# Feed-forward one slot sooner, q summed from its bank, rotation ahead of the sum of squares, and TensorE's 128-row work first

**Trace summary.** One profiled execution on the slowest core, in us unless ns is written; L12 is line 12 of the kernel. 1 busy time (PEld: TensorE's weight loads), 2 busy tenths in 40 slices (PEclk: granted clock), 3 DMA queues, 4 the chain that ended last, 5 costly groups with the idle time before them and its releaser, 6 DMA issues.

```text
span 640.8 us, 18120 instructions; the slowest of 8 cores (633.5 to 640.8 us)
## 1 busy us (share of the span) xinstructions
PE 597.0 (93%) x6240; PEld 444.3 (69%) x6240; DVE 511.0 (80%) x1954; ACT 508.5 (79%) x1685; POOL 507.1 (79%) x642
## 2 busy tenths in 40 slices
PE   5647889999999999999999999999999999999984
PEld 4424667777777777777777777777767777777763
DVE  2376879888889888899788899788889788888745
ACT  1315878988998988998989988989988889988851
POOL 1028989899789898889899889798989797989611
PEclk9858999999999999999999999999999999999985
DMA  7621131341122351221241312251211321212100
GB/s 163 158 75 36 46 84 51 70 140 49 41 73 52 71 149 39 69 58 48 69 142 51 76 39 52 72 150 38 77 48 40 72 51 38 52 38 52 38 13 22
DMA packets 60239, 43.34 MB, mean 68 GB/s; under 512 B 16118, under 2 KB 59252, under 8 KB 60148
## 3 DMA queue, kind: packets, MB, share of 16 engines
q1 hardware_dynamic: 60148, 42.18, 25.5%
HBM read 18.23 MB, written 0.33 MB: 29 GB/s over the span
## 4 chain that ended last, share of the span: by engine, by line
PE 78%; DVE 6%; ACT 4%; SPq 4%; DMA 4%; issue 2%; POOL 1%; POOLq 0%; ACTq 0%
PE bank L882 28%; PE bank L1032 10%; PE bank L997 8%; PE bank L1018 7%; PE bank L983 7%; PE bank L970 7%; PE bank L911 7%; DMA scales<-in_k_scale 3%; PE bank L933 2%; DVE rot_memory L612 2%; SPq L319 2%; ACT probs L813 2%; ACT square L767 1%; DVE sumsq L547 1%; PE bank L896 1%
## 5 line engine op out<-in xcount | busy, mean ns | idle before, releaser
L882 PE MATMUL bank<-wqkv,X 128*128 128x512 f32 x480 | 217.8, 536 | 15.4 <-DVE rot_memory L612 12.1
L677 POOL TENSOR_TENSOR rnorm<-sumsq,half_neg 128x8 f32<-128x8 f32 x120 | 205.0, 1708 | 0.0
L813 ACT ACTIVATE probs<-scores,rowmin 128x96 f32<-128x96 f32 x480 | 173.4, 370 | 0.7 <-DVE rowmin L569 0.5
L612 DVE TENSOR_TENSOR rot_memory<-bank,tables 128x512 f32<-128x512 f32 x240 | 153.8, 682 | 0.9
L653 POOL TENSOR_TENSOR probs<-probs,rsum 128x384 f32<-128x384 f32 x120 | 101.1, 842 | 49.4 <-DVE rsum L552 47.3
L767 ACT ACTIVATE square<-bank 128x512 f32<-128x512 f32 x120 | 71.7, 598 | 67.3 <-PE bank L882 67.1
L569 DVE CUSTOM_DVE_ANT_0 scores<-bank,masks,rnorm 128x96 f32<-128x96 f32 x480 | 120.5, 306 | 1.6 <-PE bank L997 1.6
L547 DVE TENSOR_REDUCE sumsq<-square 128x8 f32<-128x512 f32 x120 | 82.2, 685 | 41.8 <-ACT square L767 39.8
L882 PEld LDWEIGHTS bank<-wqkv,X 128*128 128x128 f32 x480 | 74.4, 191 | 41.8 <-issue 14.6
L668 POOL TENSOR_TENSOR rot_memory<-rot_memory 128x256 f32<-128x256 f32 x120 | 89.3, 744 | 13.7 <-DVE rot_memory L612 13.7
L813 ACT ACTIVATION_READ_ACCUMULATOR probs<-scores,rowmin 128x1 f32 x480 | 93.9, 196 | 0.0
(11 more groups left out here) (91 smaller groups left out, 757.0 us busy)
## 6 DMA issues: line engine op xcount, KB each, us to landing
vs_memory<-raw_memory SPq DMA_DIRECT2D x120, 96.0 KB, 2.1
wqkv<-in_Wqkv SPq DMA_DIRECT2D x24, 384.0 KB, 6.0
vs_memory<-raw_memory SPq DMA_DIRECT2D x120, 64.0 KB, 2.0
wo<-in_Wo SPq DMA_DIRECT2D x6, 512.0 KB, 5.4
vs_memory<-raw_memory SPq DMA_DIRECT2D x96, 32.0 KB, 1.9
w<-in_W SPq DMA_DIRECT2D x6, 341.0 KB
w<-in_W SPq DMA_DIRECT2D x6, 128.0 KB
vs_memory<-no_keys SPq DMA_DIRECT2D x24, 32.0 KB, 1.9
```

Source lines behind the costliest of these rows:

```text
L612: last = dve.tensor_tensor(rot[:, r, :, side * QH:(side + 1) * QH, :], heads[:, side, None, :, :].broadcast_to([P, 2, QH, DH]), tab[:, sid ...
L677: pool.tensor_tensor(rnorm[:, u % NORM_RING, :], sumsq[:, r, 1, :], half_neg[:, 0:2 * QH], ALU.pow).then_inc(rnorm_done, 1)
L813: last = act.activation(probs[:, u % PROB_RING, h, :], scores[:, u % SCORE_RING, h, :], ACT.Exp, bias=rowmin[:, u % SCORE_RING, h:h + 1], ...
L882: return pe.matmul(dst, X[:, WIN + t * P:WIN + (t + 1) * P], wqkv[:, l % 2, j, columns].rearrange("p a n -> p (a n)"), start=True, stop=True)
```

**Old kernel.**

- time, median of 2 runs: 648.25 us (639.77 and 656.72)
- profiled execution, its own time: 642.58 us
- its span on the slowest core: 640.8 us (cores 633.5 to 640.8)
- granted TensorE clock, by core: 0.966 to 0.972
- TensorE busy: 597.0 us, 93%
- VectorE busy: 511.0 us, 80%
- ScalarE busy: 508.5 us, 79%
- GpSimd busy: 507.1 us, 79%
- chain of waits, share on TensorE: 78%
- chain of waits, share on VectorE: 6%

**Reference program.**

```python
x = x + layernorm(linear_attention(layernorm(x)))        # once, at the start
z = layernorm(x)
for i in range(6):                                       # DEPTH
    z = attn_layer(shift_tokens(z), Wqkv[i], q_scale[i], k_scale[i], Wo[i]) + z
    z = ffn_layer(shift_tokens(z), ln_g[i], ln_b[i], W1[i], b1[i], W2[i], b2[i]) + z
x = x + layernorm(z)

def attn_layer(x, Wqkv, qs, ksc, Wo):                    # 16 heads of 64, window 32
    q, k, v = split(x @ Wqkv)                            # x: 1024 x 128, each 1024 x 1024
    q = l2norm(q) * qs;  k = l2norm(k) * ksc
    q = q * cos * scale + rotate_half(q) * sin * scale
    k = k * cos / scale + rotate_half(k) * sin / scale
    sim = masked(8 * q @ k.T)                            # own window and the one before
    return merge(softmax(sim) @ v) @ Wo

def ffn_layer(x, g, b, W1, b1, W2, b2):                  # hidden 341
    a, gate = split(layernorm(x, g, b) @ W1 + b1)
    return a * gelu(gate) @ W2 + b2
```

**Modification.** The sum Y is written by VectorE in the slot of its product (7 behind the unit) and no more in the next one, and every chunk of the feed-forward begins one slot sooner. q's sine part goes to SBUF, its cosine part stays in the bank, and their sum is read from the bank in the same slot; k's two parts are written as before. VectorE now rotates first, then writes Y, then does the residual, the sum of squares and the floor (1e-24), which was GpSimd's. The square has two buffers. The projection waits for q's sum, not for the rotation. On TensorE, the output product, the feed-forward's up products and v's projection come ahead of the scores, whose products are of 64 rows.

```diff
--- before.py
+++ after.py
@@ -51,7 +51,7 @@
 WINDOW_SLOTS = (3, 2, 3, 2, 2)
 
 K_LAG, V_LAG, QT_LAG, S_LAG, MIN_LAG, EXP_LAG, RSUM_LAG, PROBS_LAG, PT_LAG, O_LAG, OT_LAG, Y_LAG, YW_LAG = (
-    1, 2, 2, 3, 4, 4, 5, 5, 6, 6, 7, 7, 8)
+    1, 2, 2, 3, 4, 4, 5, 5, 6, 6, 7, 7, 7)
 RAW_RING, V_RING, ROT_RING, NORM_RING, SCORE_RING, PROB_RING, PT_RING, O_RING = 6, 5, 3, 5, 2, 3, 2, 2
 COPY_TURNS = 3
 
@@ -153,7 +153,7 @@
 
 
         masks = sb("masks", [P, TILES, GK])
-        square = sb("square", [P, 2 * QH, DH])
+        square = sb("square", [P, 2, 2 * QH, DH])
         sumsq = sb("sumsq", [P, ROT_RING, 2, 2 * QH])
         rnorm = sb("rnorm", [P, NORM_RING, 2 * QH])
         rot = rot_memory[:].rearrange("p (r c h d) -> p r c h d", r=ROT_RING, c=2, h=2 * QH)
@@ -198,6 +198,7 @@
             "proj_done v_done qkT_done s_done pT_done o_done y_done")
         square_done, v_kept, qk_kept, exp_done, o_kept, pT_kept = sems(
             "square_done v_kept qk_kept exp_done o_kept pT_kept")
+        q_parts_done = sem("q_parts_done")
         rot_done, qsum_done, ssq_done, min_done, rsum_done, y_written = sems(
             "rot_done qsum_done ssq_done min_done rsum_done y_written")
         floor_done, rnorm_done, ksum_done, kscale_done, probs_done = sems(
@@ -544,7 +545,31 @@
 
                     r = u % ROT_RING
                     dve.wait_ge(square_done, u + 1)
-                    dve.tensor_reduce(sumsq[:, r, 0, :], square[:], AX.X, ALU.add).then_inc(ssq_done, 1)
+                    dve.tensor_reduce(sumsq[:, r, 0, :], square[:, u % 2], AX.X, ALU.add).then_inc(ssq_done, 1)
+
+            def rotate(u):
+                l, t, j = parts(u)
+                r = u % ROT_RING
+                dve.wait_ge(square_done, u + 1)
+
+                if t == 0:
+                    dve.wait_ge(tables_set, (l + 1) * TILES)
+                tab = tables[:, l % 2, t]
+                heads = QK_PS[:].rearrange("p (s h d) -> p s h d", s=2, h=QH)
+                q = heads[:, 0]
+                dve.tensor_tensor(rot[:, r, 1, 0:QH, :], q, tab[:, 0, 1, None, :].broadcast_to([P, QH, DH]), ALU.mult)
+                dve.tensor_tensor(q, q, tab[:, 0, 0, None, :].broadcast_to([P, QH, DH]), ALU.mult).then_inc(q_parts_done, 1)
+                dve.tensor_tensor(rot[:, r, :, QH:2 * QH, :],
+                                  heads[:, 1, None, :, :].broadcast_to([P, 2, QH, DH]),
+                                  tab[:, 1, :, None, :].broadcast_to([P, 2, QH, DH]), ALU.mult).then_inc(rot_done, 1)
+                q_halves = QK_PS[:, 0:QC].rearrange("p (h a e) -> p h a e", h=QH, a=2)
+                dve.wait_ge(q_parts_done, u + 1)
+                dve.tensor_tensor(halves(u, 0, 0), q_halves, halves(u, 1, 0)[:, :, ::-1, :], ALU.add).then_inc(qsum_done, 1)
+
+            def floor_sums(u):
+                r = u % ROT_RING
+                dve.wait_ge(ssq_done, u + 1)
+                dve.tensor_scalar(sumsq[:, r, 1, :], sumsq[:, r, 0, :], 1e-24, None, ALU.max).then_inc(floor_done, 1)
 
             def invert_sums(n):
                 if (u := unit(n, RSUM_LAG)) is not None:
@@ -570,49 +595,30 @@
                             scores[:, r, h, :], S_PS[h % 2][:, (h // 2) * GK:(h // 2 + 1) * GK], masks[:, t, :],
                             rnorm[:, u % NORM_RING, h:h + 1], 3e38, ALU.add, ALU.min, rowmin[:, r, h:h + 1])
                     last.then_inc(min_done, 1)
-                if (u := unit(n, YW_LAG)) is not None and u % QUADS == QUADS - 1 and u < UNITS - 1:
-                    write_y(u)
                 if (f := chunk(n, 1)) is not None:
                     stats(f)
                 if result(n, "stats") == 0:
                     result_stats(0)
-                if (f := chunk(n, 4)) is not None:
-                    if squares_first(n):
-                        sum_squares(n)
-                    residual(f)
-                    invert_sums(n)
-                    if f % NCH == 0 and f // NCH < DEPTH - 1:
-                        dve.wait_ge(x_ready, f + 1)
-                        clear_seam()
                 if n > LAST_QT_SLOT:
                     keep_o(n)
                     if chunk(n, 4) is None:
                         invert_sums(n)
                 if (f := chunk(n, 3)) is not None:
                     gated(f, 0)
-                    if unit(n, Y_LAG) == UNITS - 1:
-                        write_y(UNITS - 1)
                     gated(f, 1)
-                if not squares_first(n):
+                if n < UNITS:
+                    rotate(n)
+                if (u := unit(n, YW_LAG)) is not None and u % QUADS == QUADS - 1:
+                    write_y(u)
+                if (f := chunk(n, 4)) is not None:
+                    invert_sums(n)
+                    residual(f)
+                    if f % NCH == 0 and f // NCH < DEPTH - 1:
+                        dve.wait_ge(x_ready, f + 1)
+                        clear_seam()
+                if n < UNITS:
                     sum_squares(n)
-                if (u := unit(n, K_LAG)) is not None:
-
-                    q_cos, q_sin = (halves(u, part, 0) for part in range(2))
-                    dve.wait_ge(rot_done, u + 1)
-                    dve.tensor_tensor(q_cos, q_cos, q_sin[:, :, ::-1, :], ALU.add).then_inc(qsum_done, 1)
-                if (u := unit(n, 0)) is not None:
-                    l, t, j = parts(u)
-                    r = u % ROT_RING
-
-                    if t == 0:
-                        dve.wait_ge(tables_set, (l + 1) * TILES)
-                    tab = tables[:, l % 2, t]
-                    heads = QK_PS[:].rearrange("p (s h d) -> p s h d", s=2, h=QH)
-                    for side in range(2):
-                        last = dve.tensor_tensor(rot[:, r, :, side * QH:(side + 1) * QH, :],
-                                                 heads[:, side, None, :, :].broadcast_to([P, 2, QH, DH]),
-                                                 tab[:, side, :, None, :].broadcast_to([P, 2, QH, DH]), ALU.mult)
-                    last.then_inc(rot_done, 1)
+                    floor_sums(n)
                 if n == RESULT_SLOTS["sum"][0]:
                     result_sum(0)
                 if (f := chunk(n, 1)) is not None:
@@ -661,8 +667,6 @@
                 if (u := unit(n, K_LAG)) is not None:
 
                     r = u % ROT_RING
-                    pool.wait_ge(ssq_done, u + 1)
-                    pool.tensor_scalar(sumsq[:, r, 1, :], sumsq[:, r, 0, :], 1e-24, None, ALU.max).then_inc(floor_done, 1)
                     k_cos, k_sin = (halves(u, part, 1) for part in range(2))
                     pool.wait_ge(rot_done, u + 1)
                     pool.tensor_tensor(k_cos, k_cos, k_sin[:, :, ::-1, :], ALU.add).then_inc(ksum_done, 1)
@@ -764,7 +768,8 @@
             def take_squares(n):
                 if (u := unit(n, 0)) is not None:
                     act.wait_ge(proj_done, u + 1)
-                    act.activation(square[:].rearrange("p h d -> p (h d)"), QK_PS[:], ACT.Square).then_inc(square_done, 1)
+                    wait(act, ssq_done, u - 1)
+                    act.activation(square[:, u % 2].rearrange("p h d -> p (h d)"), QK_PS[:], ACT.Square).then_inc(square_done, 1)
 
             def straighten(c):
 
@@ -952,7 +957,7 @@
                     if t == 0:
                         pe.wait_ge(wqkv_in[j], (l + 1) * 16)
 
-                    wait(pe, rot_done, u)
+                    wait(pe, qsum_done, u)
                     project(QK_PS[:], l, t, j, slice(0, 2)).then_inc(proj_done, 1)
                 if (f := chunk(n, 3)) is not None:
                     up(f, 1)
@@ -984,29 +989,6 @@
                                             rot[:, u % ROT_RING, 0, 2 * c:2 * c + 2].rearrange("p h d -> p (h d)"),
                                             ident[:])
                     last.then_inc(qkT_done, 1)
-                if (u := unit(n, S_LAG)) is not None:
-                    l, t, j = parts(u)
-                    if n <= O_LAG:
-                        pe.wait_ge(qk_kept, u + 1)
-
-                    wait(pe, min_done, u)
-                    for c in range(QH // 2):
-                        for side, g in TURNS:
-                            rows = slice(64 * side, 64 * side + 64)
-                            keys = t * P + g * GQ
-                            last = pe.matmul(S_PS[side][g * GQ:(g + 1) * GQ, c * GK:(c + 1) * GK],
-                                             qk_sb[rows, j, c, WIN + keys:WIN + keys + GQ],
-                                             qk_sb[rows, j, 2 + c, keys:keys + GK], start=True, stop=True)
-                    last.then_inc(s_done, 1)
-                if n < UNITS and (f := chunk(n, 3)) is not None:
-                    up(f, 2)
-                if (u := unit(n, V_LAG)) is not None:
-                    l, t, j = parts(u)
-
-                    wait(pe, pT_kept, through(n, PT_LAG))
-                    if n <= PT_LAG:
-                        wait(pe, v_kept, u)
```

(54 more changed lines are left out.)

**After the run.** New time over old: 1.0084, so slower.

The changed kernel is slower, by less than one per cent: 1.0084 times the kernel before, 95% interval 1.0068 to 1.0101, about 5 us (medians 646.72 us against 642.27 us). The profiled executions span 645.2 and 640.8 us, with core clocks of 0.964 to 0.972 and 0.966 to 0.972, so the clock plays no part.

The account below looks back on a forecast made before the run. The prediction took TensorE to bound the kernel, with a second loop through the rotation nearly as long. From the profiled span it summed 641 - 4 (slack) - 6 (TensorE's order) + 4 (Y's write) = 635 us, range 621 to 648 us.

Parts of the forecast that it names:

- TensorE bounds the slots without feed-forward work: Plain slots: TensorE's 128x512 projections start 4.11 us apart and its other products fill the time between, with little in hand.
- the loop from projection to rotation: Plain slots: 1.12 us of projection plus 2.85 us from the square's start to the rotation's end, together 3.97 us.
- One change fewer between 128-row and smaller products: TensorE's new order: saves a third of the 19.8 us issue time ahead of the first score load, 6 us.
- The loop from square to free bank: VectorE's path from square to free bank: 1.9 us against 2.25, 0.35 us of slack, 4 us back from TensorE's waits.
- Writing Y behind the rotation: Slot in which Y's transposes are issued: 0.2 us of wait in each of 18 chunks, a cost of 4 us.
- VectorE gains 0.3 us a slot: VectorE's work in every slot: about 0.3 us more by the extra instructions and the floor.
- The strongest way to the other side: Feed-forward slots: VectorE takes 36 us more, about 0.2 us a slot reach TensorE, 660 us; slower was given 0.15.

**Why the prediction was wrong.**

The prediction was 635 us, a gain of 6 against the profiled 641; the kernel lost about 5 us (ratio 1.0084, interval 1.0068 to 1.0101). Its 646.7 us lie inside the stated range of 621 to 648, but on the other side of the time before. **The main cause: the sum Y is written behind the rotation and the feed-forward starts one slot sooner, and VectorE, which takes its work in order, has no idle time left in those slots, so that the next rotation and with it the next q and k projection come late.** A slot here is the distance from one q and k projection to the next on TensorE; a layer has 20, and they are read in the layers behind the first. With these two put back and everything else as changed, a layer took 93.1 us instead of 95.3, the kernel 0.9933 (0.9896 to 0.9970) times the time before, and its undisturbed cores 630.9 us instead of 642.3. Added alone to the kernel before with TensorE's new order, the two took a layer from 93.3 to 95.4 us, there partly by Y's transposes, which waited 8.6 us for the write. With only the feed-forward a slot later, a layer took 94.4 us: 1.3 us of the loss is the write's place and 0.8 us the earlier feed-forward.

Step by step:

- *TensorE bounds the slots without feed-forward work; the loop from projection to rotation is nearly as long, 3.97 us against 4.11.* Half right. The loop was as long: the 3.97 us leave out the 0.15 us that pass from the rotation's end to the start of the next projection. With TensorE's new order alone these slots still took 4.11 us (4.12 before), with projections 4.13 us apart held by the rotation. With the shorter loop as well they took 4.02.
- *One change fewer between 128-row and smaller products saves 0.05 us a slot, 6 us.* The sign was right, the place and the size were not. TensorE's order alone gave 0.76 us a layer, nearly all of it in feed-forward slots, where an up product moved ahead of the scores, and 2.9 us in the whole (undisturbed cores 636.0 to 633.1). TensorE's own work in a plain slot did shrink, from 4.11 to 4.03 us by its starts, but that became time only with the shorter loop. The row from which the 6 us were taken went the other way: the issue time ahead of the first score load grew from 19.8 us to 35.2. The Trainium skill, page "TensorEngine Tiling (Array Packing)", section "Tiling Modes", says that changing the tiling mode drains TensorE. The trace agrees in sign: q's transposes took 0.53 us up to the scores before and take 0.44 up to the output product now. The change back costs something still, as v's projection takes 0.63 us up to the scores (0.53 up to the output product before).
- *The loop from square to free bank gets 0.35 us of slack, and 4 of the 12.1 us that the projection waits for VectorE come back.* This step failed. The piece of the loop did shrink, to 1.68 us by the starts and durations (289.44 to the end of q's sum, 290.71 + 0.41) against 2.25. But it begins with the square's end only if VectorE is free by then. In the slot of the feed-forward's statistics it began 1.3 us later, and the wait grew to 19.7 us. Even with Y put back it was 9.7 us, so 2.4 came back and not 4: nearly all of the 12.1 us stood in the first slots of the program. I took a loop between engines for the limit, without adding up VectorE's own slot in its written order.
- *Writing Y behind the rotation costs 0.2 us of wait at the transposes in 18 chunks, 4 us.* This step failed the most: wrong in place, and so in size. The transposes waited 0.7 us in all. The 0.6 us of the write came back in the slots behind: there the row minimum, the statistics and the rotation shift, and the two halves of the move cost 2.1 us a layer, 11 us in the whole (642.3 against 630.9).
- *VectorE gains 0.3 us a slot.* Right in size: 28.4 us over 120 slots, 0.24 each. Nearly all of it is the floor, 27.9 us, 0.17 us in most slots and up to 0.63 in some; why those are longer is open. The sum took this extra work for free, and it was not: taking the floor off again gave 1.1 us a layer and brought the kernel to 0.9975 (0.9940 to 1.0009) times the time before, though the plain slots did not move. The new form of q was a small gain: undone alone, a layer took 95.5 us against 95.3. On this the Trainium skill, page "VectorE: DVE Perf Modes", section "Rules for kernel authors", advises to keep the number of chained VectorE instructions small. The rows agree mildly: q's two 128x256 pieces take 0.33 to 0.34 us each to the next start, 0.68 us together, k's single 128x512 one 0.59 us.
- *The strongest way to the other side: VectorE falls behind in the feed-forward slots.* This is what happened, in kind, at 5 us instead of 19 us. But it was tied to the extra work alone, and the Y move cost more (2.1 us a layer against 1.1 for the floor). The floor or the Y move, either one taken back, was enough to remove the loss.

The sum, from the first projection of the second layer to the last one of the sixth (medians of the undisturbed profiled cores): 465.8 us before, 461.1 with TensorE's order, 460.7 with the rotation first, q's new form and the floor too, 466.8 with the write's new place, 471.6 with the earlier feed-forward, together 5.8 us more. The first layer got 2.6 us shorter (91.7 to 89.1), and the part behind the last projection 3.0 us longer (43.7 to 46.7). With TensorE's order alone that part took 46.0 us, so most of this comes with the order; no run shows by which of its products. GpSimd's relief (37 us less busy) bought nothing: with its floor given back the kernel was faster.

**What to carry to other kernels.**

For an engine that works in order, add up its slot in the written order and mark where it waits: work put ahead of a wait is partly free, the same work behind it is paid for in the next slot. An engine that is 80% busy on average can be full in the very slots into which a stage is moved; compare slots of the same role, not averages. A loop between engines is longer than its work added up, as each hand-over adds a little; compare it with the slot from start to start. And when a change bundles a gain with a loss, the single parts show it: here the other parts held 5 us of gain (undisturbed cores 636.0 to 630.9) under 11 us of loss by the Y move.

**What the runs showed of the hardware.**

- The order of TensorE's products, same instructions and same shapes, moved its own work in a slot of seven groups from 4.11 to 4.03 us, read from the starts in slots in which it does not wait.
- From the end of VectorE's rotation to the start of the projection that waited for it 0.15 us passed (224.25 to 224.40), a gap that no row of waits showed.
- By GpSimd's rows, whose spans are rough, its power of 128x8 values took 1.65 us, more than its 128x256 multiplication (0.62 us) and its 128x384 one (0.83 us). So here the operation weighed more than the number of elements.
- A wait can cost more than the work behind it: a write of 0.6 us that stood a little too late in its slot made TensorE wait 42.3 us in 29 times, 1.5 us each.
